# Graph attention with residual and layer norm on 8 cores: input pieces cut into four DMAs of 2 KB rows, a new order of tasks, and the gather's bound held in a register

## Chip, cores and metric

One Trainium2 chip, all 8 NeuronCores, one launch. Each core takes 1024 of the 8192 rows. The metric is device time in microseconds (us) of the slowest core, here as the median of the runs shown. Engines are called by the names of the profile: PE (TensorE), DVE (VectorE), ACT (ScalarE), POOL (GpSimd), SP (SyncE, which here only issues DMAs).

## Reference

```python
# x: (8192, 256) f32; adj: (8192, 8192) int32, 0 or 1, very sparse; W: (256, 256); attn: (512, 1)
h = x @ W
s1, s2 = h @ attn[:256, 0], h @ attn[256:, 0]
e = leaky_relu(s1[:, None] + s2[None, :], 0.2)
e = where(adj > 0, e, -9e15)
x = layernorm(x + elu(softmax(e, axis=1) @ h))      # eps 1e-5
```

Most rows of adj have a handful of ones. The first rows have many, a row may have none (it then averages over all rows of x).

## The kernel before

A core owns T = 8 tiles of 128 rows (t0 to t7). Its part of adj is 32 MB, read as Q = 32 pieces of 1 MB (`adj[q]`, 128 partitions of 2048 int32, so 8 KB in a row), four pieces (QUARTERS) to a tile, into a ring ADJ of 5 slots. x (8 MB) is read whole, in 8 chunks of 1 MB, each right behind an adjacency piece (X_AFTER). SP issues all of these in one sequence; the piece q waits for `packed` of piece q - 5.

Per tile the stages are:

- **pack(q)** on PE: four matmuls pack 16 columns of 0/1 into one float word each, in PSUM (`pk0` for even tiles, `pk1` for odd). With part 3 a tile's words are complete.
- **scan(t)** on DVE: finds the set bits (up to 8) and writes `ids` and `pens` of a tile.
- **gather(t)** on POOL: one indirect DMA for each of KS[t] neighbours (8, 8, 8, 7, 7, 7, 7, 6), 128 rows of 1 KB each, into the ring GATH of 3 slots. It first waits for the ids, for agg_ready of tile t - 3, and issues a tiny `pool_gate` operation.
- **dot_near(t)** and **soft_logits(t)** on DVE (`near_prod`, `z`, `lz`, `logits`), **soft_exp** and **spread_weights** on ACT (`expd`, `diag`), **aggregate(t)** on PE (`agg_ps`), copy on ACT (`aggT`), **project(t)** on PE (`h_ps`), ELU on ACT (`E`, `relu_h`), **residual(t)** on DVE (`Y`, `stats`, `mean_var`), **inverse_std(t)** on POOL (`var_eps`, `rstd`, `neg_mean`), **normalise(t)** on ACT, which also issues the store of the tile (`out<-Y`; the last tile is normalised on DVE and stored by SP).

Beside this runs one dense round for up to 32 rows of t0 and t1 that have more neighbours than slots (names with `dense_`, `cells`, `Z`, `turned`, `wide`). At its end `store_rows` on POOL scatters the dense rows over `out`; it must come behind the stores of t0 and t1, so it waits for `out_stored` of both. In the end every engine reads a count `n_left` (written on DVE by take_left) and branches over further rounds, of which there are none here.

What sets the order on each engine is a table: each task has a step number, and each engine walks over the steps and issues its tasks in that order, waiting where a semaphore isn't there yet. Nothing is reordered at run time. So a task that waits holds all that stands behind it on its engine.

Of the kernel before, what the change touches and what calls it, by code (L numbers as in the profile page):

```python
# [30 lines left out]
ADJ_RING = 5  # L31
# [9 lines left out]
def gat_resnorm(nc, x, adj, W, W_T, attn, out):  # L41
# [21 lines left out]
    DOT_ROWS = U // 2  # L63

# [4 lines left out]
    with ExitStack() as ctx:  # L69
# [129 lines left out]
        adj_loaded = [sem(f"adj_loaded{r}") for r in range(ADJ_RING)]  # L199
# [13 lines left out]
        last_loaded = sem("last_loaded")  # L213
# [77 lines left out]
        AGG_AT = (277, 337, 456, 505, 530, 560, 593, 624)  # L291
        COPY_AGG_AT = (296, 393, 475, 522, 548, 578, 609, 639)
        COPY_PROBS_AT = (366, 370, 414, 420)
        COPY_S2_AT = 302
        COUNT_AT = 592
        DENSE_ELU_AT = 448
        DENSE_EXP_AT = (353, 388)
        DENSE_NORM_AT = 463
        DENSE_PROJECT_AT = 446
        DENSE_RESIDUAL_AT = 451  # L300
        DENSE_STD_AT = 459
        DIVIDE_AT = 443
        DOT_X_AT = (87, 97, 112, 117, 136, 142, 161, 199, 214, 219, 229, 235, 240, 245, 267, 290)
        ELU_AT = (320, 395, 477, 532, 580, 596, 630, 641)
        EXP_AT = (209, 303, 423, 457, 487, 550, 585, 616)
        FOLD_AT = 438
        FOLD_PARTS_AT = 440
        GATHER_AT = ((135, 192, 313, 363, 414, 475, 522, 571), (158, 215, 341, 391, 436, 495, 544, 591))
        HEAVY_AT = 208
        INVERT_AT = (295, 388, 445, 478, 574, 580, 627, 628)  # L310
        LEAK_AT = (341, 383)
        LIST_AT = 240
        LOGITS_AT = (205, 286, 390, 439, 491, 534, 581, 616)
        MASK_AT = (331, 336)
        MEAN_AT = (87, 112, 153, 178, 186, 228, 236, 267)
        MEAN_COPY_AT = 284
        MEAN_PARTS_AT = 273
        MEAN_SUM_AT = 275
        NEAR_AT = ((166, 250, 350, 423, 479, 494, 538, 594), (192, 280, 374, 427, 484, 518, 575, 606))
        NORM_AT = (342, 454, 545, 572, 613, 633, 649, 663)  # L320
        NOTE_AT = (172, 197, 356, 389, 421, 483, 532, 585)
        NOTE_LEFT_AT = 587
        OWN_AT = (337, 345)
# [4 lines left out]
        RANK_AT = 224  # L328
        RESIDUAL_AT = (324, 414, 525, 548, 599, 620, 635, 651)
        ROW_TOP_AT = 380  # L330
        S2R_AT = (315, 318, 324, 328)
        S2_SPREAD_AT = (305, 310, 319, 323)
        S2_TURN_AT = 300
        SCALE_AT = 424
# [959 lines left out]
```

## Time and profile before

| | us |
|---|---|
| three runs | 198.41, 200.97, 201.16 (median 200.97) |
| the profiled execution, its own time | 198.39 |
| its span on core 0, the slowest | 196.6 |
| spans of the other cores | 194.6, 187.9, 194.5, 191.7, 188.3, 189.6, 184.6 |
| busy on core 0 | PE 119.9, DVE 103.7, POOL 87.1, ACT 57.4 |

No engine is busy for more than 61% of the span. The DMA engines are busy for the first 100 us, and hardly at all from 150 us on. Read the profile in that light: ask of each stretch what is waited for.

### The profile page before, as it was taken

Reading aid. Unit: us, or ns where it says so; the run is one execution under the profiler, and the core shown is the slowest. Engines: PE = TensorE matmul, PEld = TensorE weight load, DVE = VectorE, ACT = ScalarE, POOL = GpSimd, SP = SyncE. Lnnn points to the kernel's source line nnn. Section 1 sums busy time; section 2 is a strip of 40 time slices with the busy share of each in tenths; the row PEclk is TensorE's granted clock in tenths of the full one; section 3 lists DMA queues with packets and bytes.
Section 4 is the critical chain, followed back from the end, with each engine's and each line's share of the span. In section 5 each row is a group of like instructions: output and inputs, shape, how many; then the busy total and the mean of one; then the engine's idle time right before and its main releaser. Section 6 shows DMA issues by size and latency. Waiting matters only on the chain.

```text
span 196.6 us, 2721 instructions; the slowest of 8 cores (184.6 to 196.6 us)
## 1 busy us (share of the span) xinstructions
PE 119.9 (61%) x768; PEld 71.5 (36%) x768; DVE 103.7 (53%) x546; ACT 57.4 (29%) x166; POOL 87.1 (44%) x111
## 2 busy tenths in 40 slices
PE   0661439547409958989499048499799107777400
PEld 0410103112103418658345013258487007676300
DVE  1200477832889939848749053329303968575420
ACT  8000000100100006784513073041650036748400
POOL 8930000475087200078567827110178478783210
PEclk9999999885755899999799958879999955999965
DMA  5999999999999999999979970389996011100020
GB/s 100 270 320 340 365 322 340 330 334 328 345 342 323 334 330 342 343 321 320 362 203 374 286 237 3 122 275 287 341 308 229 4 28 25 53 8 27 30 65 3
DMA packets 10583, 45.81 MB, mean 233 GB/s; under 512 B 2956, under 2 KB 4743, under 8 KB 5568
## 3 DMA queue, kind: packets, MB, share of 16 engines
q1 hardware_dynamic: 6736, 42.60, 64.9%
q0 software_dynamic: 2816, 2.03, 4.3%
q10 hardware_dynamic: 1008, 0.92, 1.4%
q8 instruction: 8, 0.13, 0.3%
q14 instruction: 15, 0.12, 0.2%
HBM read 50.07 MB, written 1.08 MB: 260 GB/s over the span
## 4 chain that ended last, share of the span: by engine, by line
DMA 42%; issue 12%; POOL 11%; DVE 9%; PE 7%; another core or an unknown queue 7%; SPq 4%; ACT 3%; DVEq 1%; POOLq 1%; ACTq 0%
DMA X<-x 30%; POOL GATH L1189 7%; DMA GATH<-x,ids 7%; DMA out<-Y 5%; SPq L378 3%; PE pk L436 2%; POOL rstd L1201 2%; PE agg_ps L451 2%; DVE prod L631 1%; DVE near_prod L631 1%; PE wide L412 1%; PE misc L559 1%; ACT Y L1045 1%; DVE places L660 1%
## 5 line engine op out<-in xcount | busy, mean ns | idle before, releaser
L1189 POOL DMA_INDIRECT GATH<-x,ids x58 | 61.0, 1051 | 18.1 <-issue 18.1
L436 PE MATMUL pk<-ADJ,D 128*128 128x512 fp8e4 x128 | 40.1, 458 | 10.1 <-DMA ADJ<-adj 10.1
L451 PE MATMUL agg_ps<-diag,GATH 128*128 128x128 f32 x232 | 29.4, 288 | 12.5 <-issue 10.5
L631 DVE CUSTOM_DVE_ANT_0 prod<-X,wa 128x256 f32<-128x256 f32 x72 | 25.7, 422 | 20.0 <-DMA X<-x 20.0
L631 DVE CUSTOM_DVE_ANT_0 near_prod<-GATH,wa 128x256 f32<-128x256 f32 x58 | 22.4, 422 | 23.7 <-DMA GATH<-x,ids 12.2
L451 PEld LDWEIGHTS agg_ps<-diag,GATH 128*128 128x128 f32 x232 | 28.7, 203 | 14.4 <-issue 13.9
L1179 POOL TENSOR_TENSOR pool_gate<-pool_zero 128x1 f32<-128x1 f32 x9 | 2.4, 264 | 60.8 <-DVE pens L681 52.0
L436 PEld LDWEIGHTS pk<-ADJ,D 128*128 128x128 bf16 x128 | 12.6, 108 | 32.4 <-issue 13.0
L412 PE MATMUL wide<-X,nth 128*32 128x256 f32 x128 | 13.4, 566 | 12.5 <-DMA X<-x 12.5
L1024 ACT ACTIVATE diag<-ident,expd 128x128 f32<-128x128 f32 x66 | 20.1, 389 | 0.1
L1007 ACT ACTIVATE words<-pk 128x512 f32<-128x512 f32 x8 | 4.7, 588 | 46.7 <-DVE lead L661 46.2
L541 PE MATMUL wide<-X,Z 128*32 128x256 f32 x128 | 9.8, 464 | 7.4 <-ACT Z L1082 7.4
L412 PEld LDWEIGHTS wide<-X,nth 128*32 128x32 f32 x128 | 4.7, 149 | 21.8 <-issue 13.4
L752 DVE SCALAR_TENSOR_TENSOR Y<-E,X 128x256 f32<-128x256 f32 x8 | 3.4, 425 | 14.2 <-ACT relu_h L1040 9.5
L462 PE MATMUL h_ps<-W_sb,aggT 128*128 128x256 f32 x32 | 8.6, 391 | 3.0 <-ACT aggT L1031 2.0
L1039 ACT ACTIVATE E<-h_ps,rden 128x256 f32<-128x256 f32 x8 | 3.7, 466 | 21.3 <-DVE Y L755 9.2
L541 PEld LDWEIGHTS wide<-X,Z 128*32 128x32 f32 x128 | 4.4, 133 | 12.1 <-ACT Z L1082 7.8
L462 PEld LDWEIGHTS h_ps<-W_sb,aggT 128*128 128x128 f32 x32 | 5.5, 189 | 5.2 <-ACT aggT L1031 2.6
L1199 POOL TENSOR_TENSOR var_eps<-mean_var,eps 128x1 f32<-128x1 f32 x8 | 2.0, 249 | 11.6 <-DVE mean_var L760 11.5
L400 PE MATMUL misc<-Z,a 128*128 128x256 f32 x8 | 3.8, 654 | 4.6 <-DMA a<-attn 4.6
L657 DVE MAX8 vals<-pk 128x8 f32<-128x512 f32 x8 | 5.6, 696 | 1.4 <-issue 1.4
L1045 ACT ACTIVATE Y<-Y,neg_mean,rstd 128x256 f32<-128x256 f32 x7 | 4.2, 597 | 6.9 <-POOL neg_mean L1204 6.8
(150 smaller groups left out, 157.7 us busy)
## 6 DMA issues: line engine op xcount, KB each, us to landing
ADJ<-adj SPq DMA_DIRECT2D x31, 1024.0 KB
X<-x SPq DMA_DIRECT2D x8, 1024.0 KB, 23.6
ADJ<-adj SPq DMA_DIRECT2D x2, 512.0 KB
GATH<-x,ids POOLq DMA_INDIRECT x58, 7.2
out<-Y ACTq DMA_DIRECT2D x7, 128.0 KB
Z<-W_T SPq DMA_DIRECT2D x1, 256.0 KB, 2.9
W_sb<-W SPq DMA_DIRECT2D x1, 256.0 KB
out<-Y SPq DMA_DIRECT2D x1, 128.0 KB
```

Of the source, the lines that this page charges most:

```text
L378: sp.dma_start(ADJ[:, q % ADJ_RING, :], adj[q]).then_inc(adj_loaded[q % ADJ_RING], 16)
L412: done = nc.tensor.matmul(mean_ps[strip, 0:D], nth[:], X[:, j, :], start=(j < STRIPS), stop=(j >= NX - STRIPS))
L436: done = nc.tensor.matmul(pk[t % 2][:], D16[:, k, :], low_bytes[:, 4 * b * BW:4 * (b + 1) * BW:4], start=(k == 0), stop=(k == BLOCKS - 1))
L451: done = nc.tensor.matmul(agg_ps[:, c * P:(c + 1) * P], rows, diag[:, k, :], start=(k == 1 and c == 0), stop=(k == 0 and c == C - 1))
L462: done = nc.tensor.matmul(h_ps[:, 0:D], aggT[:, t % 2, c * P:(c + 1) * P], W_sb[:, c, :], start=(c == 0), stop=(c == C - 1))
L541: done = nc.tensor.matmul(wide[strip, 0:D], Z[:, i, strip], X[:, g * TURNS + i, :], start=(i == 0), stop=(i == TURNS - 1))
L631: dve.tensor_tensor_reduce(products[:, n % 2, :], rows, wa[:, a, :], 1.0, 0.0, ALU.mult, ALU.add, to)\
L657: dve.max(vals[:, 0:FOUND], from_words).then_inc(scan_steps, 1)
L1007: act.activation(words[:, t, :], pk[t % 2][:], ACT.Copy, accum_out=word_sum[:, t:t + 1])\
L1024: act.activation(diag[:, k, :], ident[:], ACT.Copy, scale=expd[:, t % 2, k:k + 1])\
L1045: act.activation(y, y, ACT.Identity, bias=neg_mean[:, 0:1], scale=rstd[:, 0:1]).then_inc(normed, 1)
L1189: pool.indirect_dma_start(out=GATH[:, r, k * D:(k + 1) * D], out_offset=None, in_=x, in_offset=bass.IndirectOffsetOnAxis(ap=ids[:, r, k:k ...
```

## The change

Three edits:

1. Each piece of adj and each chunk of x is requested as four DMAs (SPLIT, X_SPLIT) with rows of 2 KB instead of one with rows of 8 KB. An adjacency quarter is just the input of one matmul of pack; each quarter of each ring slot has a semaphore of its own, and pack waits before each of its four matmuls. The two-part special case of the last piece goes. The bytes, their order and the ring stay.
2. All step numbers of the table are new.
3. The bound of the indirect DMA is put in a register once instead of being given as a number at each call, which takes one MOVE away ahead of each gather on POOL.

```diff
+    SPLIT = 4
+    SW = QW // SPLIT
+    X_SPLIT = 4
...
-        adj_loaded = [sem(f"adj_loaded{r}") for r in range(ADJ_RING)]
+        adj_loaded = [[sem(f"adj_loaded{r}_{h}") for h in range(SPLIT)] for r in range(ADJ_RING)]
-        last_loaded = sem("last_loaded")
...
-        COUNT_AT = 592
+        COUNT_AT = 647
...
-        TAKE_LEFT_AT = 593
+        TAKE_LEFT_AT = 670
...
-                if q < Q - 1:
-                    sp.dma_start(ADJ[:, q % ADJ_RING, :], adj[q]).then_inc(adj_loaded[q % ADJ_RING], 16)
-                else:
-                    half = QW // 2
-                    sp.dma_start(ADJ[:, q % ADJ_RING, 0:half], adj[q, :, 0:half])\
-                        .then_inc(adj_loaded[q % ADJ_RING], 16)
-                    sp.dma_start(ADJ[:, q % ADJ_RING, half:], adj[q, :, half:]).then_inc(last_loaded, 16)
+                for h in range(SPLIT):
+                    part = slice(h * SW, (h + 1) * SW)
+                    sp.dma_start(ADJ[:, q % ADJ_RING, part], adj[q, :, part])\
+                        .then_inc(adj_loaded[q % ADJ_RING][h], 16)
                 for c in due(X_AFTER, q):
-                    sp.dma_start(X[:, U * c:U * (c + 1), :], x_chunks[c]).then_inc(x_loaded[c], 16)
+                    for h in range(X_SPLIT):
+                        first, end = U * h // X_SPLIT, U * (h + 1) // X_SPLIT
+                        sp.dma_start(X[:, U * c + first:U * c + end, :], x_chunks[c, :, first:end, :])\
+                            .then_inc(x_loaded[c], 16)
...
-                pe.wait_ge(x_loaded[c], 16)
+                pe.wait_ge(x_loaded[c], 16 * X_SPLIT)
...
-                pe.wait_ge(adj_loaded[q % ADJ_RING], 16 * (q // ADJ_RING + 1))
...
-                    if q == Q - 1 and b == QB // 2:
-                        pe.wait_ge(last_loaded, 16)
+                    if b * BW % SW == 0:
+                        pe.wait_ge(adj_loaded[q % ADJ_RING][b * BW // SW], 16 * (q // ADJ_RING + 1))
...
-                dve.wait_ge(x_loaded[c], 16)
+                dve.wait_ge(x_loaded[c], 16 * X_SPLIT)
...
+            last_row = pool.to_reg(N - 1)
...
-                        bounds_check=N - 1, oob_is_err=False).then_inc(gathered[r][k], 16)
+                        bounds_check=last_row, oob_is_err=False).then_inc(gathered[r][k], 16)
```

What the table moves, at the three places of which the prediction speaks. First DVE around scan(6). Before, the logits of t4 come, then the first three dots of t5's gathered rows (`near_prod`), then scan(6):

```order
L735 TENSOR_REDUCE neg_max<-logits 128x1
L631 ISA near_prod,s2_near<-GATH,wa 128x256
...
L657 MAX vals<-pk0 128x8
L660 MAX_INDEX places<-vals,pk0 128x8
...
L681 TENSOR_SCALAR pens<-best 128x7
L631 ISA near_prod,s2_near<-GATH,wa 128x256
```

With the change the same logits are followed by residual(2), then scan(6), and only then the dots of t5:

```order
L736 TENSOR_REDUCE neg_max<-logits 128x1
L753 SCALAR_TENSOR_TENSOR Y<-E,X 128x256
...
L761 BN_AGGR mean_var<-stats 128x2
...
L658 MAX vals<-pk0 128x8
L661 MAX_INDEX places<-vals,pk0 128x8
...
L682 TENSOR_SCALAR pens<-best 128x7
L632 ISA near_prod,s2_near<-GATH,wa 128x256
```

So scan(6) no longer stands behind anything that needs t5's gathered rows, and residual(2), which stood behind the second part of those dots, now stands ahead of it. Scan(7) too stood between the two halves of t6's dots, and now stands ahead of both.

Second, ACT around the store of t1. Before, it comes behind the dense round's ELU and the words of t4:

```order
L1082 ACTIVATE Z<-turned1 128x512
L1016 ACTIVATE expd,den<-logits,neg_max 128x9
...
L1090 ACTIVATE dense_E<-misc,dense_rden 32x256
L1091 ACTIVATE dense_relu<-misc,dense_rden 32x256
L1007 ACTIVATE words,word_sum<-pk0 128x512
L1045 ACTIVATE Y<-Y,neg_mean,rstd 128x256
L1047 DMA out<-Y 128x256
```

With the change it stands between the third and the fourth copy of the turned cells (`Z`):

```order
L1083 ACTIVATE Z<-turned0 128x512
L1046 ACTIVATE Y<-Y,neg_mean,rstd 128x256
L1048 DMA out<-Y 128x256
L1083 ACTIVATE Z<-turned1 128x512
...
L1025 ACTIVATE diag<-ident,expd 128x128 x9
...
L1092 ACTIVATE dense_relu<-misc,dense_rden 32x256
```

The store of t1 moved ahead of the end of the dense round, and inverse_std(1) on POOL moved ahead of t4's gathers with it.

Third, POOL from the scatter of the dense rows to t7's gathers. Before:

```order
L1225 DMA out<-dense_y,dense_rows 1024x256
L1179 TENSOR_TENSOR pool_gate<-pool_zero 128x1
L1189 DMA GATH<-x,ids 128x256 x7
L1179 TENSOR_TENSOR pool_gate<-pool_zero 128x1
L1189 DMA GATH<-x,ids 128x256 x3
L1199 TENSOR_TENSOR var_eps<-mean_var,eps 128x1
...
L1189 DMA GATH<-x,ids 128x256 x4
L1199 TENSOR_TENSOR var_eps<-mean_var,eps 128x1
...
L1189 DMA GATH<-x,ids 128x256 x6
```

With the change:

```order
L1228 DMA out<-dense_y,dense_rows 1024x256
L1182 TENSOR_TENSOR pool_gate<-pool_zero 128x1
L1192 DMA GATH<-x,ids 128x256 x7
L1202 TENSOR_TENSOR var_eps<-mean_var,eps 128x1
...
L1182 TENSOR_TENSOR pool_gate<-pool_zero 128x1
L1192 DMA GATH<-x,ids 128x256 x7
L1202 TENSOR_TENSOR var_eps<-mean_var,eps 128x1
...
L1192 DMA GATH<-x,ids 128x256 x6
```

The number of gathers is the same; inverse_std(2) moved from the middle of t6's gathers to ahead of them. In words only: on DVE the second half of `leak` moved ahead of the second half of t2's dots; pack(16) moved ahead of the dense round's turns on PE; and count_left and take_left (which writes `n_left`) moved from ahead of t7's dots to behind everything else.

## Rows read from the trace of the kernel before

**Rows 1.** Spans and mean granted clock, core by core.

```profile
core 0: 196.6 us, clock 0.865
core 7: 184.6 us, clock 0.859
```

**Rows 2.** Core 0 by stretches: busy us of each engine, clock, DMA share, GB/s.

```profile
20.00:95.00 75.00, 50.02 (x309) 25.15 (x309) 52.26 (x272) 17.15 (x42) 27.60 (x29) 0.86 0.99 335
120.00:125.00 5.00, 2.32 (x32) 0.78 (x20) 0.34 (x1) 0.00 (x0) 3.03 (x3) 1.00 0.04 3
155.00:175.00 20.00, 10.56 (x67) 9.75 (x68) 14.81 (x78) 10.57 (x34) 15.59 (x21) 0.74 0.11 29
```

**Rows 3.** POOL in order of time: start, us, operation, in brackets idle before it.

```profile
131.91 0.18 POOL L1209 TENSOR_TENSOR dense_var_eps<-dense_mv,eps 32x1 f32<-32x1 f32 x1 [8.04 <-DVE dense_mv L907]
...
141.38 0.19 POOL L1179 TENSOR_TENSOR pool_gate<-pool_zero 128x1 f32<-128x1 f32 x1 [8.65 <-DMA out<-Y]
...
143.54 1.08 POOL L1189 DMA_INDIRECT GATH<-x,ids  x1 [0.15 <-issue]
...
151.48 1.02 POOL L1189 DMA_INDIRECT GATH<-x,ids  x1 [0.30 <-issue]
154.66 0.36 POOL L1179 TENSOR_TENSOR pool_gate<-pool_zero 128x1 f32<-128x1 f32 x1 [2.16 <-DVE pens L681]
155.38 1.19 POOL L1189 DMA_INDIRECT GATH<-x,ids  x1 [0.35 <-issue]
...
159.20 0.20 POOL L1199 TENSOR_TENSOR var_eps<-mean_var,eps 128x1 f32<-128x1 f32 x1
...
161.09 1.09 POOL L1189 DMA_INDIRECT GATH<-x,ids  x1 [0.44 <-issue]
...
168.10 1.10 POOL L1189 DMA_INDIRECT GATH<-x,ids  x1 [0.16 <-issue]
...
174.82 1.01 POOL L1189 DMA_INDIRECT GATH<-x,ids  x1 [0.30 <-issue]
```

**Rows 4.** The chain of waits, its piece ahead of the scatter of the dense rows.

```profile
131.36 9.77 DMA out<-Y
```

**Rows 5.** DVE in order of time, from t2's dots to scan(6).

```profile
102.14 0.43 DVE L631 CUSTOM_DVE_ANT_0 near_prod<-GATH,wa 128x256 f32<-128x256 f32 x1 [1.98 <-DMA GATH<-x,ids]
...
135.60 0.17 DVE L679 TENSOR_SCALAR ids<-best 128x8 uint32<-128x8 f32 x1
...
150.79 0.43 DVE L631 CUSTOM_DVE_ANT_0 near_prod<-GATH,wa 128x256 f32<-128x256 f32 x1 [11.17 <-issue]
...
151.96 0.69 DVE L657 MAX8 vals<-pk 128x8 f32<-128x512 f32 x1
```

**Rows 6.** PE in order of time: aggregate(2), then the last packs of t6 and t7.

```profile
131.33 3.73 PE L451 MATMUL agg_ps<-diag,GATH 128*128 128x128 f32 x32
...
137.11 2.87 PE L436 MATMUL pk<-ADJ,D 128*128 128x512 fp8e4 x12
...
150.04 2.87 PE L436 MATMUL pk<-ADJ,D 128*128 128x512 fp8e4 x12
```

**Rows 7.** SP's queue at the start: four adjacency requests.

```profile
1.79 2.25 SPq L378 DMA_DIRECT2D ADJ<-adj  x4
```

**Rows 8.** DMA queues: packets, MB, share of 16 engines; from 20 to 95 us, then 148 to 149.

```profile
q1 hardware_dynamic: 3515, 23.85, 92.5%
q0 software_dynamic: 960, 1.18, 6.4%
...
q1 hardware_dynamic: 105, 0.38, 92.3%
```

**Rows 9.** The same for the whole span, queue of ACT's stores, from the page.

```profile
q10 hardware_dynamic: 1008, 0.92, 1.4%
```

**Rows 10.** The gather's line: the register instruction ahead of each.

```profile
L1189 POOLq MOVE  x58: 29/29/29, 36.0 to 170.0; - x58
```

**Rows 11.** The end: last normalise on DVE, POOL's load of n_left, POOL's last wait.

```profile
188.53 0.41 DVE L765 TENSOR_SCALAR Y<-Y,mean_var,rstd 128x256 f32<-128x256 f32 x1 [0.94 <-POOL rstd L1201]
L366 POOLq TENSOR_LOAD <-n_left x1: 507/507/507, 187.9 to 187.9; - x1
...
L69 POOLq DRAIN  x1: 4964/4964/4964, 191.4 to 191.4; - x1
```

More of the change, by code:

```diff
@@ L299, in gat_resnorm @@
[L299 to L320, printed above, removed]
@@ new lines, in gat_resnorm @@
+        ELU_AT = (324, 372, 502, 537, 575, 604, 632, 643)
+        EXP_AT = (266, 315, 429, 481, 524, 545, 588, 622)
+        FOLD_AT = 430
+        FOLD_PARTS_AT = 444
+        GATHER_AT = ((138, 196, 319, 370, 418, 480, 528, 574), (161, 219, 348, 390, 436, 500, 546, 594))
+        HEAVY_AT = 203
+        INVERT_AT = (301, 322, 442, 499, 557, 591, 610, 628)
+        LEAK_AT = (355, 387)
+        LIST_AT = 251
+        LOGITS_AT = (262, 302, 426, 483, 500, 558, 587, 617)
+        MASK_AT = (341, 346)
@@ new lines, in gat_resnorm @@
+        MEAN_AT = (91, 116, 140, 165, 232, 236, 241, 271)
+        MEAN_COPY_AT = 289
+        MEAN_PARTS_AT = 277
+        MEAN_SUM_AT = 279
+        NEAR_AT = ((214, 289, 378, 443, 487, 526, 577, 601), (235, 295, 418, 450, 491, 551, 581, 611))
+        NORM_AT = (357, 421, 541, 579, 617, 636, 653, 668)
+        NOTE_AT = (139, 196, 339, 377, 424, 497, 531, 599)
+        NOTE_LEFT_AT = 605
+        OWN_AT = (348, 353)
+        PACK_AT = (41, 54, 66, 120, 125, 129, 153, 178, 202, 227, 261, 301, 318, 331, 336, 341,
+                   364, 383, 396, 400, 440, 445, 451, 456, 479, 484, 490, 503, 524, 533, 554, 559)
@@ new lines, in gat_resnorm @@
+        PARTS_AT = 441
+        PROJECT_AT = (314, 369, 495, 529, 565, 589, 615, 643)
+        RANK_AT = 246
+        RESIDUAL_AT = (328, 392, 503, 544, 592, 621, 639, 656)
+        ROW_TOP_AT = 384
+        S2R_AT = (310, 320, 328, 333)
+        S2_SPREAD_AT = (305, 310, 323, 327)
+        S2_TURN_AT = 300
+        SCALE_AT = 428
+        SCAN_AT = (125, 161, 305, 360, 399, 470, 513, 561)
+        SPREAD_TOP_AT = 414
+        STD_AT = (342, 412, 522, 568, 611, 628, 647, 664)
+        STORE_AT = 468
@@ L351, in rounds @@
+        SUM_AT = (387, 405, 423, 431)
+        SUM_RANKS_AT = 245
+        TAKE_AT = 282
+        TAKE_LEFT_AT = 670
+        TAKE_ROWS_AT = 373
+        TOP_AT = 351
+        TURN_AT = (373, 378, 415, 418)
+        TURN_TOP_AT = 377
+        UNPACK_AT = (319, 336)
+        WEIGHTS_AT = (278, 337, 432, 492, 527, 565, 594, 624)
+        WORDS_AT = (132, 190, 316, 377, 443, 489, 520, 583)
+        STEPS = 671
         def rounds(eng, n, first, body):
```

45 lines of the change are left out of this document (11 added, 34 removed).

## The prediction

> **What bounds the kernel now.** I read the spans of the cores first, then the stretches of the slowest core, then the chain of waits back from the end, then each engine of that chain in order of time. Core 0 sets the time with 196.6 us; core 7 does the same work in 184.6 [rows 1]. From 20 to 95 us the DMA engines are busy for 0.99 of the time at 335 GB/s: there the kernel is bound by reading adj and x, and the order of tasks matters little. From 120 to 125 us they move 3 GB/s, and from 155 to 175 us 29 GB/s, while POOL is busy for 15.59 of 20 us [rows 2]. So the last 60 us are a matter of order, and their thread runs through POOL, which issues the gathers.
>
> The reader is to see two gaps in POOL's thread [rows 3]. The dense round's rstd is begun at 131.91 us, but the operation ahead of the scatter starts at 141.38, and 8.65 us of idle ahead of it end with the store `out<-Y`. The chain of waits has the same store: issued at 131.36, it takes 9.77 us to land beside the stream [rows 4]. It is t1's. Only behind the scatter, at 143.54, does POOL come to t5's gathers, whose ids were written at 135.60 [rows 5]. The second gap follows: t6's gathers start at 155.38, though t6's last pack was done at 137.11 + 2.87 = 139.98 [rows 6]. Scan(6) starts only at 151.96, because DVE stood idle for 11.17 us ahead of a dot of t5's rows, with which scan(6) queues [rows 5]. After that POOL goes on nearly without a gap: t7's first gather at 168.10, the last one of all at 174.82 [rows 3], the last normalise at 188.53 [rows 11].
>
> **The order, on POOL.** The store of t1 is now issued between the copies of the turned cells. Those stand ahead of the dense round's last steps, so at its measured 9.77 us it lands before the dense rows are ready at about 133 us. The 8.65 us go. What is late next for t5's gathers is the later of its ids (135.8) and aggregate(2), which frees the ring slot: begun at 131.33, with the mean's matmuls behind it done at about 135.5 [rows 6]. With the gate's 0.72 us (154.66 to 155.38) the first gather of t5 starts at 136.5 instead of 143.54.
>
> For the tile step I take the measured one: from t6's first gather to t7's are 168.10 - 155.38 = 12.72 us, with seven gathers and two inverse_std. One of these, from 159.20 to 161.09, costs 1.89 us [rows 3]. The new steps hold one each: 10.83 us. So t6 starts at 147.3 and t7 at 158.2, and the last gather starts 6.72 us on, at 164.9 instead of 174.82. That is 9.9 us.
>
> Is the rest there in time? Scan(6) no longer stands behind t5's dots: t6's words are done at 140.0, a scan takes 154.66 - 151.96 = 2.7 us, so its ids come at 142.7, wanted at 146.6. Residual(2), which inverse_std(2) needs, stood behind those same dots and now stands ahead of scan(6). T7's words are done at 150.04 + 2.87 = 152.9 [rows 6], its ids at 155.6, wanted at 157.5. This is the thinnest cover, 1.9 us. If it fails, each us goes straight to the end. The tail from the last gather on keeps its length, since it holds the same steps for t7.
>
> **The order, at the end.** Taking `n_left` now stands behind the last normalise on DVE. Before, POOL loaded it at 187.9, while DVE's last work still ran, and the span ended 8.7 us later, most of that in a DRAIN of 4.96 us [rows 11]. Now the load can start only behind the last normalise (188.94 - 9.9 = 179.0) and a small cast, at about 179.3, and the span ends 8.7 us later at 188.0. Against 196.6 that is 8.6 us; 1.3 us of the gain are given back here.
>
> **The order, ahead of this.** The second half of `leak` no longer waits behind a dot that idled 1.98 us for t2's rows [rows 5], and pack(16) runs before the turns. Against that the fourth `Z` copy on ACT now queues behind t1's normalise, hence behind inverse_std(1), which stands behind t3's gathers. Both bear on the dense round, whose end frees t5's packs. Bounds: a gain of 2 us (the wait named) and 0 (PE is held by ACT there anyway). I take a gain of 1.
>
> **Register.** One MOVE of 29 ns goes ahead of each of 58 gathers [rows 10]. The 20 of t5 to t7 are on the path: 20 x 0.029 = 0.6 us gained. The rest lies in idle time of POOL. The 0.30 us ahead of each gather that the rows call issue stay, but for this.
>
> **Four DMAs in place of one.** SP issues four requests in 2.25 us [rows 7], 0.56 us each. With 256 KB a request that allows 470 GB/s, above the 335 used, and SP has nothing else to do until the end: no cost. The packets become four times as many. By the queue rows [rows 8] the stream with 8 KB rows costs 0.925 x 16 x 75 / 23.85 = 46.5 us of one engine for a MB. Two rows bound smaller packets from below: at 148 us, with the 4 KB rows of the last piece, 0.923 x 16 / 0.38 = 38.9 us; ACT's stores with 1 KB rows, 0.014 x 16 x 196.6 / 0.92 = 47.9 us [rows 9], an excess of 1.4 us a MB, or 1.3 ns a packet. From above: the gathers' scattered 1 KB rows cost 0.064 x 16 x 75 / 1.18 = 65.1 us a MB, an excess of 23 ns for a packet of 1.23 KB. The new requests are regular, as the 4 KB ones are, and so nearest to them: I take 0.
>
> The Trainium skill speaks against this edit: "DMA: Bandwidth & Descriptors", section "Rules for kernel authors", wants at least 1 MiB a DMA. By the fit in the same page's anatomy section (2.0 us + bytes at 436 GB/s) a 1 MB request takes an estimated 4.4 us and four of 256 KB 10.4 us; were they served one by one the kernel would take over 400 us. The trace already serves a MB in 3.1 us, so the fixed parts overlap, and I don't follow the rule here.
>
> Pack now waits before each matmul. Where data is late, three of the four matmuls are done ahead of the last quarter; where it is not, a wait can break the pipelining: twelve matmuls in a row take 2.87 us [rows 6], 0.24 each. Four packs of t5 hold 12 such waits on the path to scan(5); if each cost a further 0.15 us, 1.8 us. Between 0 and 1.8 I take 0.5 lost, as the semaphores are long set when PE comes to these packs.
>
> **Sum.** -8.6 (POOL's thread and the end) - 0.6 (MOVEs) - 1.0 (ahead) + 0.5 (waits) + 0 (packets) = -9.7 us. The profiled execution took 198.39, so it would take 188.7. Against the median of the three runs, 200.97, I predict **191.3 us**. About 2% (4 us) is what a measurement of this kernel tells from no change.
>
> **Rivals.**
> *Small packets let others through (faster).* A store or gather waits behind fewer bytes at each turn. The store took 9.77 us [rows 4], and t5's first rows 143.54 to 150.79, 7.2 us. If landings under load halve, the dense round and t5's words come up to 5 us earlier: 186, and down to 182. The same page, section "Queues, rings and completion order", has the engines take turns between queues at packet granularity, which points this way; no row before shows 2 KB packets. Chance 0.12.
> *The new chain is late elsewhere (within 2%).* Core 0's DMA idles from 120 us because PE's packs were late; if the new order makes the dense round later (the Z copy behind inverse_std(1)), t5's and t7's words come late and eat the 1.9 us cover. At 6 us late: 197.3. For: the cover is thin. Against: most slack elsewhere is 4 us. Chance 0.15.
> *The store is still waited for.* T1's store, issued behind inverse_std(1), is late all the same, or t5 is held by something else, and only scan(6)'s gain of 3 us is left: 198. Chance 0.04.
> *Each packet has a price (slower).* Place: the stream up to t5's last piece, 32 MB, 256 packets on each engine before and 1024 after. At the gathers' 23 ns the 768 added cost 17.6 us: 191.3 + 17.6 = 208.9. It decides the sign from 9.7 / 768 = 12.6 ns a packet. For: the gather rows. Against: both rows with regular packets. Chance 0.10.
>
> **Numbers.** The forecast has 0.59, with a range of its own of 187 to 195.5: 1.8 for the waits, 1 to 2 for what lies ahead, 3 for the cover. The whole range, 182.5 to 202, takes in the first three rivals, and of the slower one the lighter half. Faster by over 2% (under 196.9): 0.12 + 0.57 and a cheap packet's 0.02, 0.71; within 2% 0.18; slower 0.11.
>
> **What would show it.** POOL: no idle on `out<-Y` ahead of the scatter, t5's to t7's gathers in one run, the last start some 22 to 24 us from the span's end. DVE: scan(6) ahead of t5's dots, without their wait. The end: POOL's load of n_left behind DVE's last normalise. Queue q1: about four times the packets, GB/s from 20 to 95 us still about 335; if it is under 310 the packet's price is real. The forecast fails if t7's ids come after t6's gathers are through, or if aggregate(2) comes later than 135.5.

## The result: 8% slower, and the profile after

The changed kernel takes 215.49 us (median of four runs, 215.18 to 216.79), the kernel before 199.84 beside it (198.41 to 201.16). The ratio is 1.081, with a 95% interval of 1.063 to 1.099. Some executions of every kernel here run longer, with the cores of one half of the chip at a lower granted clock: a ratio that is given with an interval leaves those out, a median takes in all. Forecast were 191.3 us, with a range up to 202. The measured time lies outside of it, on the side of the rival in which each packet has a price (208.9).

The spans of the cores come first, as [rows 1]. The slowest core is now core 7, and the cores lie up to 24 us apart, against 12 before.

```profile
core 0: 198.1 us, clock 0.870
core 3: 191.3 us, clock 0.798
core 7: 215.0 us, clock 0.764
```

The stretch from 20 to 95 us on core 7 answers to [rows 2]. In the columns of that view, the last three are PE's clock, the DMA engines' share and GB/s.

```profile
20.00:95.00 75.00, 38.77 (x218) 15.22 (x218) 39.29 (x222) 5.31 (x18) 17.75 (x18) 0.63 0.96 274
155.00:175.00 20.00, 17.49 (x116) 12.90 (x115) 13.99 (x79) 9.31 (x31) 14.56 (x18) 1.00 0.90 316
```

The engines that move the data are nearly as busy as before (0.96 against 0.99), and they bring 274 GB/s where it was 335, on core 7 as on core 0. The mean over the cores is 285 against 335. The prediction set the mark: under 310, the price is real. From 155 to 175 us, where core 0 moved 29 GB/s and core 7 31 before, the stream still runs at 316. On core 7 it was over by 145 us; now it runs until past 170. The queue rows (packets, MB, share), core 7 from 20 to 95 us and then the page's for the whole span, answer to [rows 8]:

```profile
q1 hardware_dynamic: 10876, 19.57, 90.8%
```

```profile
q1 hardware_dynamic: 23872, 42.61, 68.4%
GATH<-x,ids POOLq DMA_INDIRECT x58, 7.6
```

The packets are 1.80 KB (19.57 MB / 10876) in place of 6.79 KB; a few small ones are among them, so the means lie under the 2 and 8 KB of the rows. The last row is the median time of a gather from issue to landing: 7.6 us on core 7, and 7.2 before. In the mean over the cores it is 7.3 in both. Here the small packets of the stream did not let gathers through faster.

POOL's thread on core 7 answers to [rows 3] (start, us, operation, idle before it):

```profile
45.79 0.19 POOL L1182 TENSOR_TENSOR pool_gate<-pool_zero 128x1 f32<-128x1 f32 x1 [34.04 <-DVE pens L682]
...
154.63 0.19 POOL L1182 TENSOR_TENSOR pool_gate<-pool_zero 128x1 f32<-128x1 f32 x1 [0.59 <-DVE dense_y L914]
155.46 0.93 POOL L1228 DMA_INDIRECT out<-dense_y,dense_rows  x1 [0.63 <-POOL pool_gate L1182]
157.18 0.18 POOL L1182 TENSOR_TENSOR pool_gate<-pool_zero 128x1 f32<-128x1 f32 x1 [0.79 <-DVE pens L682]
157.52 1.06 POOL L1192 DMA_INDIRECT GATH<-x,ids  x1 [0.17 <-issue]
...
169.02 1.16 POOL L1192 DMA_INDIRECT GATH<-x,ids  x1 [0.46 <-issue]
...
182.23 0.19 POOL L1182 TENSOR_TENSOR pool_gate<-pool_zero 128x1 f32<-128x1 f32 x1 [3.04 <-DVE pens L682]
182.59 1.30 POOL L1192 DMA_INDIRECT GATH<-x,ids  x1 [0.16 <-issue]
...
189.45 1.00 POOL L1192 DMA_INDIRECT GATH<-x,ids  x1 [0.27 <-issue]
...
196.31 0.19 POOL L1202 TENSOR_TENSOR var_eps<-mean_var,eps 128x1 f32<-128x1 f32 x1 [4.22 <-DVE mean_var L761]
200.60 0.19 POOL L1202 TENSOR_TENSOR var_eps<-mean_var,eps 128x1 f32<-128x1 f32 x1 [3.11 <-DVE mean_var L761]
```

The wait for the store is gone: 7.11 us stood ahead of the scatter's gate on core 7 (8.65 on core 0), now 0.59, and it ends with the dense rows themselves. T5's, t6's and t7's gathers follow one another, with one larger gap of 3.04 us for t7's ids, the cover that was called thin. So the waits that the new order was to take out are out. But the first gate of all stands at 45.79 us on core 7, with 34 us of idle for its ids, where it stood at 34.55 with 22.80; and the dense round's rstd begins at 153.22 us on this core, where it began at 120.43 (137.5 against 125.9 in the mean over the cores). The input comes late, and with it all that needs it. DVE shows the moved scan(6), as [rows 5]: the last operation of residual(2) starts at 163.40, scan(6) comes right behind it without any idle time, and t5's dots (L632) come after it.

```profile
163.40 0.18 DVE L761 BATCH_NORM_AGGREGATE mean_var<-stats 128x2 f32<-128x6 f32 x1
...
163.53 0.70 DVE L658 MAX8 vals<-pk 128x8 f32<-128x512 f32 x1
...
168.08 0.42 DVE L632 CUSTOM_DVE_ANT_0 near_prod<-GATH,wa 128x256 f32<-128x256 f32 x1
```

The end, as [rows 11]: the last normalise, and now the count behind it.

```profile
205.00 0.41 DVE L766 TENSOR_SCALAR Y<-Y,mean_var,rstd 128x256 f32<-128x256 f32 x1 [0.94 <-POOL rstd L1204]
205.33 0.14 DVE L830 CAST n_left<-pk 1x1 int32<-1x1 f32 x1
```

### The profile page after: what moved, and what is told of

It is laid out like the page before. It is cut to its first block, busy times and chain, and to the rows that moved or that the text cites. A ratio compares the mean times of both kernels' runs of the same rounds, so it can differ in the third digit from the quotient of the medians.

```text
span 215.0 us, 2783 instructions; the slowest of 8 cores (191.3 to 215.0 us)
## 1 busy us (share of the span) xinstructions
PE 130.7 (61%) x768; PEld 75.5 (35%) x768; DVE 102.1 (47%) x546; ACT 56.9 (26%) x166; POOL 85.1 (40%) x111
## 4 chain that ended last, share of the span: by engine, by line
PE 23%; SPq 20%; DVE 12%; DMA 12%; issue 9%; ACT 9%; another core or an unknown queue 7%; DVEq 1%; POOL 1%; ACTq 0%; POOLq 0%
SPq L381 13%; SPq L386 7%; DMA ADJ<-adj 6%; DMA X<-x 6%; PE wide L542 6%; PE agg_ps L452 6%; PE pk L437 4%; PE wide L414 3%; DVE prod L632 3%; ACT diag L1025 3%; PE h_ps L463 2%; DVEq L752 1%; DVE places L661 1%; DVE near_prod L632 1%
## 5 line engine op out<-in xcount | busy, mean ns | idle before, releaser
L1192 POOL DMA_INDIRECT GATH<-x,ids x58 | 62.1, 1071 | 15.0 <-issue 14.5
L437 PE MATMUL pk<-ADJ,D 128*128 128x512 fp8e4 x128 | 45.4, 464 | 23.2 <-DMA ADJ<-adj 16.2
L632 DVE CUSTOM_DVE_ANT_0 prod<-X,wa 128x256 f32<-128x256 f32 x72 | 25.5, 419 | 23.3 <-DMA X<-x 23.3
L437 PEld LDWEIGHTS pk<-ADJ,D 128*128 128x128 bf16 x128 | 12.8, 105 | 51.6 <-DMA ADJ<-adj 22.4
L452 PEld LDWEIGHTS agg_ps<-diag,GATH 128*128 128x128 f32 x232 | 30.1, 210 | 1.8 <-issue 1.1
L452 PE MATMUL agg_ps<-diag,GATH 128*128 128x128 f32 x232 | 30.1, 293 | 0.8 <-ACT diag L1025 0.8
L632 DVE CUSTOM_DVE_ANT_0 near_prod<-GATH,wa 128x256 f32<-128x256 f32 x58 | 21.2, 420 | 1.2 <-DMA GATH<-x,ids 0.8
L463 PE MATMUL h_ps<-W_sb,aggT 128*128 128x256 f32 x32 | 10.8, 468 | 11.6 <-ACT aggT L1032 6.6
L542 PE MATMUL wide<-X,Z 128*32 128x256 f32 x128 | 12.8, 445 | 6.7 <-issue 3.5
L463 PEld LDWEIGHTS h_ps<-W_sb,aggT 128*128 128x128 f32 x32 | 6.5, 222 | 15.4 <-ACT aggT L1032 8.7
L1017 ACT ACTIVATE expd<-logits,neg_max 128x8 f32<-128x8 f32 (+2 forms) x8 | 2.4, 294 | 29.4 <-DVE neg_max L736 24.0
L1032 ACT ACTIVATE aggT<-agg_ps 128x256 f32<-128x256 f32 x8 | 3.1, 384 | 26.3 <-remote 13.3
L753 DVE SCALAR_TENSOR_TENSOR Y<-E,X 128x256 f32<-128x256 f32 x8 | 3.4, 424 | 10.2 <-ACT Y L1046 6.3
## 6 DMA issues: line engine op xcount, KB each, us to landing
out<-Y ACTq DMA_DIRECT2D x7, 128.0 KB
out<-Y SPq DMA_DIRECT2D x1, 128.0 KB
```

The lines of the kernel that those rows point to most:

```text
L437: done = nc.tensor.matmul(pk[t % 2][:], D16[:, k, :], low_bytes[:, 4 * b * BW:4 * (b + 1) * BW:4], start=(k == 0), stop=(k == BLOCKS - 1))
L452: done = nc.tensor.matmul(agg_ps[:, c * P:(c + 1) * P], rows, diag[:, k, :], start=(k == 1 and c == 0), stop=(k == 0 and c == C - 1))
L463: done = nc.tensor.matmul(h_ps[:, 0:D], aggT[:, t % 2, c * P:(c + 1) * P], W_sb[:, c, :], start=(c == 0), stop=(c == C - 1))
L542: done = nc.tensor.matmul(wide[strip, 0:D], Z[:, i, strip], X[:, g * TURNS + i, :], start=(i == 0), stop=(i == TURNS - 1))
L632: dve.tensor_tensor_reduce(products[:, n % 2, :], rows, wa[:, a, :], 1.0, 0.0, ALU.mult, ALU.add, to)\
L1192: pool.indirect_dma_start(out=GATH[:, r, k * D:(k + 1) * D], out_offset=None, in_=x, in_offset=bass.IndirectOffsetOnAxis(ap=ids[:, r, k:k ...
```

## Experiments

Sixteen runs were made, three of them repeats of an earlier kernel, in five groups on five chips, each beside the kernel before. One table holds what they gave, but for the two that only stream: GB/s from 20 to 95 us, start of the last gather and time from there to the span's end, each as the mean over the eight cores of the profiled run, and the median time with that of before on the same chip. Comparing means over cores matters here: the slowest core alone moves by more than 20 us from run to run.

| kernel | order | requests per MB, rows | GB/s | last gather | tail | us (before) |
|---|---|---|---|---|---|---|
| before | old | 1, 8 KB | 335 | 168.6 | 22.4 | |
| order_only | new | 1, 8 KB | 333 | 159.9 | 24.7 | 196.61 (197.78) |
| after_8kb | new | 1, 8 KB | 331 | 159.4 | 24.5 | 193.89 (198.81) |
| order_early_count | new | 1, 8 KB | 332 | 159.8 | 23.2 | 193.33 (199.55) |
| early_count_again | new | 1, 8 KB | 333 | 159.0 | 22.4 | 192.72 (198.81) |
| one_request | old | 1, adj as packed 2 KB | 318 | 168.2 | 22.8 | 198.57 (199.55) |
| runs_2kb | old | 2, each twice 2 KB | 316 | 172.0 | 23.1 | 206.32 (197.78) |
| packed_both | old | 4, packed 2 KB | 311 | 167.6 | 23.2 | 200.02 (197.50) |
| halves | old | 2, 4 KB | 304 | 175.9 | 22.5 | 206.61 (199.55) |
| packed_quarters | old | 4, adj packed, x not | 303 | 173.5 | 23.0 | 204.91 (199.55) |
| split_only | old | 4, 2 KB | 296 | 178.4 | 22.8 | 210.27 (197.78) |
| split_again | old | 4, 2 KB | 295 | 177.7 | 22.9 | 210.70 (197.50) |
| four_by_rows | old | 4 of 32 partitions, 8 KB | 225 | 211.2 | 23.3 | 244.05 (197.78) |
| after_packed | new | 4, packed 2 KB | 305 | 168.3 | 24.2 | 204.81 (200.39) |
| changed kernel | new | 4, 2 KB | 285 | 175.6 | 24.5 | 215.49 (199.84) |
| after_again | new | 4, 2 KB | 283 | 176.5 | 24.3 | 214.51 (200.39) |

### The change taken apart

**The split alone**, with the old table: only the requests and the semaphores of the diff.

> Before's order and gather, only the four requests of 2 KB rows. Packet theory (a packet of the stream costs a fixed some 17 ns beside its bytes): 275 to 290 GB/s from 20 to 95 us, the time near 216 (before + 16). Order theory (the new table makes the loss): 335 GB/s or a little less, and 199 to 202.

**The table alone**: the changed kernel's step numbers in the kernel before.

> Before's requests and gather, only the new table of steps. Packet theory: the terms of the prediction for the order hold on their own, 190 to 193, no idle of POOL on a store ahead of the scatter. Order theory: 205 to 216.

The split alone gives 210.27 us, 12.5 above before, and the stream falls to 296 GB/s. The table alone gives a stream of 333 GB/s and its last gather starts 8.7 us earlier in the mean. So the miss is the split. Of the order's 8.7 us, 2.3 go again in the tail, and what is left arrives unevenly: cores 0 to 3 end at 177 to 181 us in the profiled run, cores 4 to 7 at 188 to 193. So it is in all runs of this group: the mean end of cores 0 to 3 went from 188.8 to 179.4 us (medians over the runs), that of cores 4 to 7 from 192.2 to 192.1, and the time follows the later half. The median came down by 1.2 us only, with runs of 194.26 to 219.15: this run by itself shows no gain in time.

**Other ways to cut a MB**, with the old order. x is cut like adj in each, and the waits follow. Two requests, each of which takes every other 2 KB of a row:

```diff
-                    sp.dma_start(ADJ[:, q % ADJ_RING, :], adj[q]).then_inc(adj_loaded[q % ADJ_RING], 16)
+                    for b in range(2):
+                        sp.dma_start(every_other(ADJ[:, q % ADJ_RING, :], b), every_other(adj[q], b))\
+                            .then_inc(adj_loaded[q % ADJ_RING], 16)
...
```

> Before's order; each MB as two requests, each with two separate runs of 2 KB in a row, so that a packet is 2 KB as in the change but the number of requests doubles instead of being fourfold. Packet theory: 275 to 290 GB/s and 214 to 217, as split_only. Request theory (each request has a price): a third of the loss, 315 GB/s and 203 to 206.

Four requests of 32 partitions with whole rows of 8 KB:

```diff
+                    for h in range(4):
+                        some = slice(32 * h, 32 * (h + 1))
+                        sp.dma_start(ADJ[some, q % ADJ_RING, :], adj[q, some]).then_inc(adj_loaded[q % ADJ_RING], 16)
...
```

> Before's order; each MB as four requests of 32 partitions with rows of 8 KB, so the requests are as many as in the change and the packets stay 8 KB. Packet theory: 335 GB/s and 199 to 202. Request theory: 275 to 290 GB/s and about 216.

And two requests of 4 KB rows (SPLIT = 2, X_SPLIT = 2):

> The order of before, two requests for each MB of adj and x, rows of 4 KB. Mean over the cores of what the stream's queue moves from 20 to 95 us: before 335 GB/s, two requests with 2 KB runs 316, four requests with 2 KB rows 296. Request theory (about 0.10 us of the stream for each added request, 3 ns or less for each added packet): 321 to 325 GB/s and about 203 us against 197.8. Packet theory (only the size of a packet counts; the 2 KB kernels as measured, half the number of packets here): 325 to 328 GB/s, 201. Pitch or placement theory (what counts is how the addresses lie): no number of its own, near one of the two.

The stretches from 20 to 95 us, core 0: first of four_by_rows, then of halves.

```profile
20.00:95.00 75.00, 30.57 (x156) 10.12 (x157) 34.89 (x201) 1.77 (x6) 17.70 (x18) 0.73 1.03 231
```

```profile
20.00:95.00 75.00, 45.09 (x274) 20.81 (x275) 47.33 (x257) 13.13 (x36) 22.38 (x24) 0.71 0.99 302
```

Whole 8 KB rows, and yet the slowest of all: size of packet alone can't be what counts. The stream of halves is slower than that of runs_2kb (304 against 316 GB/s), with the same number of requests and half the packets, which neither the packet theory (325 to 328) nor the request theory (321 to 325) allows. Both were wrong in part.

One regularity stands in all of these: the two cores 0/1, 2/3, 4/5 and 6/7 add up. Before, each pair moves 666 to 672 GB/s; in split_only the cores move 305, 287, 310, 281, 307, 284, 286, 305, and each pair 591 or 592. The loss looks like one of two cores together. That pointed to what they share, and to the addresses in it.

### Where the 2 KB lie

In the change each request takes 2 KB out of every 8 KB. Three kernels change that. The host lays an adjacency piece out so that its quarters are 256 KB in one stretch each:

```diff
-            "adj": np.ascontiguousarray(own.transpose(0, 2, 1, 3)).reshape(tiles * QUARTERS, P, n // QUARTERS),
+            "adj": np.ascontiguousarray(own.transpose(0, 2, 1, 3).reshape(tiles * QUARTERS, P, 4, n // QUARTERS // 4)
+                                        .transpose(0, 2, 1, 3)),
```

It is read by four requests of packed rows (x still with the pitch), or by one request of four runs a partition:

> As the split into four with the order of before, but the quarter of an adjacency piece lies in HBM as 256 KB in one stretch (rows of 2 KB right behind one another), instead of 2 KB out of every 8 KB. Same number of requests, packets and bytes; X as in the split. Request theory: nothing changes, 296 GB/s and 210 us. Packet theory: the same, 296 and 210. Placement theory (the four requests of a piece each jump over 8 KB and share HBM rows with one another): adj is back at its old rate, 320 GB/s or more and under 203 us.

> The order of before, one request for each MB again, X as before with 8 KB rows, but adj laid out so that the one request reads four runs of 2 KB for each partition: packets of 2 KB without more requests. Request theory: 325 to 333 GB/s and 198 to 201 us. Packet theory (17 ns for each added packet, from the split into four): 32 MB of adj pay, 8 MB of x do not: about 300 GB/s and 208 us.

packed_quarters: 303 GB/s and 204.91 us; one_request: 318 and 198.57. Rows from 20 to 95 us on core 0, of one_request:

```profile
20.00:95.00 75.00, 50.47 (x308) 25.21 (x309) 51.12 (x268) 14.77 (x38) 25.88 (x27) 0.71 1.00 318
```

Packets of 2 KB in one request cost 5% of the rate and nothing that the time shows. Packing only adj gives back a part. Then x was packed too (a second copy, beside the one that the gathers read), with the split run again next to it:

```diff
-                        sp.dma_start(X[:, U * c + first:U * c + end, :], x_chunks[c, :, first:end, :])\
+                        sp.dma_start(X[:, U * c + first:U * c + end, :], x_quarters[c, h])\
```

> The order of before, four requests per MB with 2 KB packets for adj and x, but both laid out so that each quarter is one stretch of 256 KB (x a second time, beside the x that the gathers read). Address theory: the stream is at 315 to 325 GB/s and the time within 2% of before, 198 to 202. Request theory: as the split with pitch, 296 GB/s and 207 to 210. Packet theory of 17 ns: the same, 296 and 207 to 210.

> The split into four requests with the order of before once more, beside the packed one on the same chip: 296 GB/s and 205 to 211 us, as measured on another chip.

Core 0 from 20 to 95 us, packed_both and then split_again:

```profile
20.00:95.00 75.00, 52.80 (x302) 25.28 (x303) 50.14 (x264) 14.53 (x38) 24.91 (x27) 0.69 1.00 311
```

```profile
20.00:95.00 75.00, 43.57 (x230) 17.63 (x231) 42.96 (x240) 6.82 (x24) 17.77 (x18) 0.62 0.97 286
```

The same requests, packets and semaphores: 311 GB/s and 200.02 us with packed quarters (ratio to before 1.017, 0.993 to 1.041), 295 and 210.70 with the pitch. Of the 13.2 us in the medians, 10.7 go with the pitch (the distance of 8 KB from one 2 KB piece to the next). By the rates its share is smaller: for the 41.9 MB of the 40 pieces, as an estimate, from 335 to 311 GB/s are 9.7 us and from 311 to 295 another 7.3. The first part is not felt in this order: the last gather starts at 167.6 us, before at 168.6.

No run varied the pitch itself. That pieces of 2 KB out of every 8 KB are dear is shown; that a distance other than 8 KB would be cheaper, or dearer, is not.

### The stream by itself

Two kernels only stream adj, a ring of five pieces, a full stop between stages.

> No computation: SP alone streams pieces of adj into the ring, 6 MB in each stage with a full stop between stages, eight forms of request on all cores (then the same in reverse order), and last the forms 1 x 8 KB, 4 x 2 KB, 2 x 4 KB on the even cores alone. Its output is not the reference's. Shared-memory theory (the speeds of cores 0/1, 2/3, 4/5, 6/7 add up to a constant in every kernel so far: 672 GB/s before, 591 with four requests): with the odd cores silent an even core moves clearly more than 335 GB/s with 8 KB rows, or at least four 2 KB requests no longer cost anything against one of 8 KB. Engine theory (each added request or packet takes time of the 16 DMA engines of a core): the even cores alone show the same loss, 10% or more, between the forms. Among the forms on all cores, request theory: 1 x 8 KB and one request of packed 2 KB rows within 3% of each other, the forms with four requests 10% slower, eight 20% slower. Packet theory: all forms with 2 KB packets alike. Address theory: packed forms fast, whatever the number of requests.

> Streams of adj alone again, 12 MB in each stage, each form twice (forwards and backwards), then on the even cores alone. Output is not the reference's. Address theory (four requests of a piece each read 2 KB out of every 8 KB; that reads badly, the number of requests costs little): a stage of four 2 KB requests takes 10% or more above one request of 8 KB rows, four requests of packed 2 KB rows within 4% of it. Request theory: both forms of four 10% above. Packet theory: these two and the single packed request all alike above. On the even cores alone 8 KB rows move above 400 GB/s; if four 2 KB requests lose under 5% there, what they lose beside a neighbour is lost in the memory that two cores share. Four requests of 32 partitions each: about 220 GB/s with all cores, and as slow alone if the engines' writes are what holds them; if the shared memory is, clearly faster alone.

The first had short stages (6 pieces) and scattered by 10% from core to core; its two stages of eight 1 KB requests, one behind the other, took 52 to 60 us together, because SP needs 0.56 us for each of their 96 requests. The long one is the one to read. Core 0, issuing rows of SP: a stage begins with its first request, and the next row's start ends it. L59 is one request of 8 KB rows, L71 four of 2 KB, L65 two of 4 KB, L82 two of twice 2 KB, L88 one of packed 2 KB runs, L95 four packed, L77 four of 32 partitions.

```profile
10.43 25.79 SPq L59 DMA_DIRECT2D ADJ<-adj  x12
50.06 36.37 SPq L71 DMA_DIRECT2D ADJ<-adj  x48
95.37 27.00 SPq L65 DMA_DIRECT2D ADJ<-adj  x24
137.02 32.00 SPq L82 DMA_DIRECT2D ADJ<-adj  x24
180.45 28.37 SPq L88 DMA_DIRECT2D ADJ<-adj  x12
222.37 30.75 SPq L95 DMA_DIRECT2D ADJ<-adj  x48
263.18 38.12 SPq L77 DMA_DIRECT2D ADJ<-adj  x48
323.24 30.33 SPq L95 DMA_DIRECT2D ADJ<-adj  x48
```

Mean of a stage of 12 pieces over the cores and both passes, in us (lowest and highest):

| form | us | against 8 KB rows |
|---|---|---|
| one, 8 KB rows | 40.6 (36.9 to 43.4) | |
| one, packed 2 KB runs | 41.9 (40.8 to 43.2) | +1.3 |
| four, packed 2 KB | 42.3 (40.6 to 45.4) | +1.7 |
| two, 4 KB rows | 42.8 (41.1 to 46.4) | +2.2 |
| two, twice 2 KB | 44.4 (42.3 to 46.6) | +3.8 |
| four, 2 KB rows (the change) | 46.1 (43.7 to 48.5) | +5.5 |
| four of 32 partitions | 59.9 (59.2 to 60.3) | +19.3 |

Read it as three steps: 2 KB packets cost 1.3 us, four requests in place of one 0.4, the pitch 3.8. For the kernel's 40 pieces (times 40/12) that is 4.3, 1.3 and 12.7 us, together 18.3. The address theory holds; the request theory (both forms of four 10% above) and the packet theory (all alike) fall. By it a packet costs 1.3 us / 288 added on each engine = 4.5 ns. The two smaller steps are rough. The last stage of 8 KB rows on the odd cores ends with the program; without those four the mean is 39.8 us, and the packet's step 2.1 us, or 7 ns. And neighbours drift apart (cores 0 and 1 by some 8 us at the seventh stage), so a stage is partly beside another form.

Last, the even cores alone. Core 6 of the long kernel, each row in the middle of a stage: two requests of 4 KB rows, one of 8 KB rows, four of 2 KB rows, four packed.

```profile
600.00:615.00 15.00, 0.00 (x0) 1.00 1.03 413
630.00:645.00 15.00, 0.00 (x0) 1.00 1.01 424
670.00:690.00 20.00, 0.00 (x0) 1.00 1.05 389
705.00:725.00 20.00, 0.00 (x0) 1.00 1.06 387
```

A core without its neighbour moves 424 GB/s instead of 335: beside one, the bound is shared. And alone the pitch costs nothing once a stage is under way: 389 GB/s with it, 387 without (386 and 387 on core 4). What stays is the packet. By 387 against 424 GB/s a MB takes 0.24 us more, which is some 10 ns for each of the 24 packets added on an engine, as an estimate; 413 with 4 KB packets gives 8 ns. So the price of the pitch arises where two cores read at once, that of the packet on a core's own engines. Whole stages are a poorer measure: 8 KB rows took 32.2 to 36.9 us alone against 40.6, those with 2 KB packets 35.8 to 60.7, since they start slowly. Core 0 wavered between 327 and 397 GB/s with the pitch, and core 2's packed stage stayed near 220 throughout, for a reason that was not found. The four requests of 32 partitions were as slow alone (59.8 to 60.3 us) as beside the neighbour: their bound is the core's own.

### The changed kernel, its own parts undone

**Only the requests put back**, and beside it the count put back too (COUNT_AT = 616, TAKE_LEFT_AT = 629), a version that ran twice.

> The new table and the register bound with the 8 KB requests of before, but count_left and take_left put ahead of t7's aggregate and residual again (steps 616 and 629 in place of 647 and 670). The step of the prediction that says 1.3 us are given back at the end: POOL's load of n_left comes while DVE still works, the span ends 21.8 to 23.5 us after the last gather starts instead of 25.1, and the time is 1 to 2 us under the new table's 196.6: about 195, with 335 GB/s in the stream. If the load of n_left isn't what sets the end: no difference, 196.6.

> The changed kernel with the split alone undone: its table, its register, its late n_left, but the requests of before (1 MB, 8 KB rows). If the split is the whole of the miss: 196 us or less, 333 GB/s in the stream, and 1 to 2 us above the kernel with the early count. If the order or the register has a part in it: over 200.

> The kernel with new table, register and early count once more, on the same chip as the one above, in more rounds. Expected 193 to 195 us, 3% under before and 1.3 us under the late count, if the load of n_left sets the end there; no difference from it otherwise.

With 8 KB requests the changed kernel takes 193.89 us, 0.975 of before. With the split it took 215.49, 1.078 of before. The early count gives 192.72, with a ratio to before of 0.963 (0.955 to 0.971), the fastest version here; its first run gave 0.972 (0.961 to 0.982). POOL's load of the count on core 7, late and then early:

```profile
L366 POOLq TENSOR_LOAD <-n_left x1: 515/515/515, 182.2 to 182.2; - x1
```

```profile
L366 POOLq TENSOR_LOAD <-n_left x1: 517/517/517, 179.6 to 179.6; - x1
```

In the first the load comes behind the last normalise (181.68 + 0.41), in the second ahead of it (180.19). The tail is 24.5 against 22.4 us in the mean (23.2 in the first run of that version). The late count costs 1.3 to 2.1 us in the tail; the 1.2 us between the medians are less than the runs scatter.

**The whole change on packed data**, and the change itself once more beside it:

> The changed kernel complete (new table, register, four requests of 2 KB rows with semaphores of their own), with adj and x laid out so that each request reads one stretch of 256 KB. Address theory: as with the order of before, the stream comes back to 311 GB/s and most of the loss with it: of 22 us between the changed kernel and the same with 8 KB requests, 15 or more are gained, 197 to 201 us. If the loss in the new order has another part (the dense round late on single cores): it stays above 205.

> The changed kernel once more, beside the packed one on the same chip: 213 to 217 us and 285 GB/s, as first measured, if the 22 us between it and its 8 KB form are no difference between chips; 206 to 210 if they are.

Core 0 from 20 to 95 us, after_packed and after_again:

```profile
20.00:95.00 75.00, 46.44 (x272) 21.18 (x273) 48.78 (x265) 13.45 (x39) 23.08 (x25) 0.69 1.01 305
```

```profile
20.00:95.00 75.00, 36.23 (x216) 14.74 (x217) 40.19 (x228) 5.59 (x19) 17.42 (x18) 0.67 0.97 273
```

214.51 us fall to 204.81 by the layout alone. It did not reach the 197 to 201 expected: in the profiled run one core (1) ended at 202.6, the others at 188.9 to 194.3. At the 8 KB form's 0.975 of before, no split would be 195.4 us on this chip, so the layout gives back 9.7 of 19.1 us: in the changed kernel the pitch is about half of the loss. The other half came with the 2 KB packets and the four requests, and these runs do not part it further.

## Why the prediction was wrong

**The step that failed** is "Four DMAs in place of one", the term of 0. It was costed by packets, between 1.3 and 23 ns, and set to 0 because the 4 KB rows of the last piece moved fast at 148 us [rows 8]. Three things were wrong with that row. It showed one core's last MB, when the stream was nearly over: core 0 moved 416 and 397 GB/s in the two us from 148, more than a core gets beside a streaming neighbour (335). So 4 KB rows with the bound to themselves were set against 8 KB rows beside a neighbour; with the neighbour silent, 8 KB rows move 424 and 4 KB rows 413. It had two requests, not four. And it could not show the price of the pitch, since I asked only how large a packet is and how many there are, never where it lies. The measured term is +16.2 us in the mean start of the last gather (175.6 - 159.4), and about 21 in the time: 215.49 / 199.84 is 1.078, the 8 KB form's ratio 0.975. The rate is of this size: 40 pieces are 41.9 MB, at 331 GB/s 126.7 us, at 285 147.2, which is 20.5 more, an estimate that takes the whole stream at the rate of that stretch. The rival at 208.9 had the right place and sign, by a wrong mechanism: a packet costs 4.5 to 10 ns, not 23, and that 208.9 lies near the result is luck.

**The rule that I set aside** (the Trainium skill, "DMA: Bandwidth & Descriptors", section "Rules for kernel authors") wants at least 1 MiB a DMA. Followed, it would have avoided the loss. What the runs show is narrower: four requests of 256 KB cost 1% more than one of a MB (42.3 against 41.9 us), if each reads one stretch and the packets are alike. The fit that the prediction quotes beside that rule is stated for requests issued from GpSimd; these come from SP. The Trainium skill has a rule nearer to the cause on the same page: section "Latency and other measured facts" reports that copies slow down at row pitches that are large powers of two, with figures for 512 KiB and more, and recommends tiles laid out contiguously. Here the pitch is 8 KB, the loss 9% (46.1 against 42.3), and tiles laid out contiguously take it away. Whether it is the power of two that counts here, no run shows.

**The order, on POOL: right on half of the cores.** -9.9 was forecast on core 0. With the new table alone cores 0 to 3 start their last gather 16.5 us earlier in the mean (171.4 to 154.9), cores 4 to 7 only 0.9 (165.8 to 164.9). The mean of all, -8.7, is near the forecast by luck. The store's wait is gone on all of them, and scan(6) goes ahead of t5's dots. But on cores 4 to 7 the dense round now comes later: its rstd begins at 128.0 us in the mean, before at 123.2, while on the others it moved from 128.6 to 121.0. Core 7, before and then in order_only:

```profile
120.43 0.18 POOL L1209 TENSOR_TENSOR dense_var_eps<-dense_mv,eps 32x1 f32<-32x1 f32 x1 [1.95 <-DVE dense_mv L907]
```

```profile
127.54 0.18 POOL L1209 TENSOR_TENSOR dense_var_eps<-dense_mv,eps 32x1 f32<-32x1 f32 x1 [8.99 <-DVE dense_mv L907]
157.24 0.19 POOL L1179 TENSOR_TENSOR pool_gate<-pool_zero 128x1 f32<-128x1 f32 x1 [3.32 <-DVE pens L681]
```

T5's gathers start at 132.22 us there, before at 130.52, and the thin cover failed by 3.3 us (the second row). This is the rival "the new chain is late elsewhere", on the half of the chip that sets the time. So a second step missed. Without the split, and the waits in pack that go with it, the prediction's terms add up to -10.2 us, and with 8 KB requests the time fell by 4.9 (198.81 to 193.89): cores 0 to 3 end 12.4 us earlier there, cores 4 to 7 4.4.

**The end: right in kind.** Forecast were 1.3 us given back; 1.3 to 2.1 were (tail 24.5 against 23.2 and 22.4).

**Register: wrong.** The MOVE of 29 ns is gone, but the 0.30 us between gathers are still 0.30 on core 0 and 0.27 on core 7, as they were on those cores before. It ran inside that gap. The term of -0.6 is 0 among the gathers. Order_only and after_8kb differ in it alone, and their last gathers start at 159.9 and 159.4 us, on two chips. The gap differs between cores, so the same core must be compared.

**Ahead of this, and the waits in pack.** The dense round's rstd begins 1.4 to 1.9 us earlier in the mean over the cores, with the new table and 8 KB requests, where 1.0 was forecast; but that is the mean of the two unlike halves above. The waits in pack (+0.5) were not measured apart.

**Small packets let others through:** true for t1's store, and barely for the gathers. Forecast was that landings might halve, a gather's to 3.6 us. In packed_both, with the old order, the gathers of the eight cores take 6.2 to 6.9 us (medians), before 7.0 to 7.9. The wait for the store is down from 8.65 us to 4.85 on core 0, and from 7.6 to 5.3 in the mean over the cores:

```profile
129.10 0.47 POOL L1180 TENSOR_TENSOR pool_gate<-pool_zero 128x1 f32<-128x1 f32 x1 [4.85 <-DMA out<-Y]
```

The old order hardly feels a stream at 311 GB/s (last gather 167.6 against 168.6), while the new one does: after_packed starts its last gather 8.9 us later than after_8kb. The shorter wait, which the new order no longer has to give, is 2.3 us of this difference. The larger part is there earlier: the dense round's rstd begins 0.8 us later in the one (126.7 against 125.9) and 5.9 in the other (129.9 against 124.0). Why is not shown, nor why the split with the pitch costs some 21 us of time in the new order and 13 in the old.

**What stays open.** The changed kernel's slowest core stands 15 us above its mean (215.0 and 200.1). On core 7 PE does the dense round's `wide` matmuls a few at a time, with gaps that the profile puts down to no semaphore and no data:

```profile
138.58 0.42 PE L542 MATMUL wide<-X,Z 128*32 128x256 f32 x2 [0.88 <-issue]
140.06 0.62 PE L542 MATMUL wide<-X,Z 128*32 128x256 f32 x3 [1.06 <-issue]
141.54 1.09 PE L542 MATMUL wide<-X,Z 128*32 128x256 f32 x4 [0.85 <-issue]
```

Such gaps exist before, too (one of 6.8 us on core 1), and in the profiled runs with the new table and 8 KB requests on three or four of the cores 4 to 7, which also keep least of the order's gain (order_only: 188 to 193 us on these, 177 to 181 on the others). On the chip of after_packed and after_again they are on cores 0 to 3, and there those are the late half. What the engine waits for was not found. Nor is it clear why runs_2kb streams faster than halves in the kernel (316 and 304), when it is the other way round in the stream alone (44.4 and 42.8).

## What to carry to other kernels

A request is not costed by its bytes and packets alone: look at which addresses it touches, and whether two cores' streams share the memory behind them. If pieces of a row are wanted one by one, lay them out so that each is one stretch, or don't split; no run here shows a gain from the finer waits. A row read near the end of a stream may be one with the neighbour silent, and is no measure for the stream itself. A mean over cores can agree with a forecast while no single core does: look at the cores by halves of the chip. And test a combined change part by part, on one chip.

## What the runs showed of the hardware

- Two neighbouring cores share a bound of 666 to 672 GB/s when both read 8 KB rows; a core alone moved 424 GB/s. Where one of them got more in the same kernel (runs_2kb: 331 and 300), the other got that much less.
- Four requests that each take 2 KB out of every 8 KB cost 9% against packed ones while two cores stream (46.1 against 42.3 us), and nothing in the middle of a lone core's stage (389 and 387 GB/s).
- Requests that cover 32 neighbouring partitions run at 219 to 231 GB/s in the kernel on all cores, and take as long with the neighbour silent. By the Trainium skill, "SBUF — State Buffer", section "Door 1: The DMA port swizzle", 32 neighbouring partitions reach 8 of the 16 ports that DMAs write through; half of the 435 GB/s that it gives for 16 is 218 as an estimate, and the trace agrees.
- A packet of 2 KB in place of a quarter of 8 KB costs some 10 ns of its DMA engine on a lone core (387 against 424 GB/s), and 4.5 to 7 ns of a stage's time while two cores stream. Both are estimates from the stages above.
